# A two-layer graph network on one core: fewer middle-stage steps, small loads on ScalarE's queue, two banks in turn ahead of the second layer

## The chip, the cores and the metric

The kernel runs on one core of one Trainium2 chip. Times are device microseconds (us) of one execution; the time before is the median of three runs. One further execution was profiled, and every row shown below comes from that one.

## The reference, cut to what matters

There are 12,500 nodes with 128 features and 400,000 edges that are sorted by receiver (`dst`). Two layers each normalise the nodes, gather a row for every edge, weigh it, add it up by receiver, and add the result to the nodes.

```
h = relu(layernorm(x))
x = x + segment_sum(edge_weight * h[src], dst) @ W.T + b          # first layer
h = relu(layernorm(x))
s, v = h[:, :32] @ W_up_s, h[:, 32:] @ W_up_v                      # scalars and vectors
w0..w3 = split(silu(silu(edge_attr_8 @ A1 + b1) @ A2 + b2) @ A3)   # an MLP over the edges
m = [s*y_s*w0, (v . y_v)*w3, s*y_v*w1, v*y_s*w2]  of row src        # per edge, y = edge_attr_4
x = x + segment_sum(m, dst) / 10 @ W_out                           # second layer
```

## The kernel before, in words

The 400,000 edges are 3,125 tiles of 128 edges. Five tiles make an item (G = 5), five items a body (BODY = 5), five bodies a macro; there are 625 items, 125 bodies and 25 macros. Every engine runs its own instruction stream, written out by hand, and the streams meet at semaphores: `after(engine, turn, semaphore, value)` waits for a value and counts a turn.

**Prologue.** SyncE (SP) loads x in four parts and a tail (lines 277 and 280), then the edge data of the first macro and 43 small weight loads (294, 300), then stores the 14 groups of normalised rows to `h_table` (304), and when all have landed it raises `table_ready`. VectorE (DVE) first runs `vote_bounds` (the place of each item's window of 64 receivers is read from the sorted `dst`, and it is checked that no item spans more), then the statistics of the 14 groups (656 to 671), with `vote_order` (is `dst` sorted) after group 3 and `judge` after group 5. ScalarE (ACT) normalises each group (457). GpSimd (POOL) issues five loads of single int32 elements of `dst` (395 to 405) and the load of W (407), then fills `ones`, `iota_free`, `ident` and a large part of `agg` (414). ACT issues `d1`, the 1.5 MB copy of `dst` that is checked for order (448).

**Middle stage (first layer).** POOL gathers each tile's 128 rows from `h_table` by one indirect DMA (434). It may run five items ahead (`rows` holds 25 tiles); item k+5 waits until item k has been used (`L.used`). For each item PE multiplies the rows with a one-hot matrix that DVE builds (799) and DVE adds the sums into a window of `agg` (783). After the items named in `STEPS[0]`, a *step* finishes 128 receivers: ACT stages their sums, PE multiplies with W (1028, 1029), DVE adds x and takes the statistics (813 to 826), ACT normalises, PE transposes and multiplies with W_up (1023, 1034), and SP stores 128 rows of `x_table` (315) and of `up_table` (320). `turn` on PE and `copy_turned` on ACT transpose the edge data of the next macro.

**Second layer.** POOL gathers from `up_table`; at its start it also issues the first edge features (420, 422). Ahead of its first item PE and ACT run a chain: six rounds of `turn` (989 to 992, 980) that write one bank, `b_turn`, each emptied by `copy_turned` (446) before the next round; four rounds of `hidden1` (999) that write one bank, `b_mlp`, each emptied by `silu_hidden1` (512); then `hidden2` (1005), `edge_weights` (1016), and the messages. DVE's `mix` of both halves of item k (881, 884) is what lets POOL gather item k+5.

Of the kernel before, what the change touches and what calls it, by code (L numbers as in the profile page):

```python
# [6 lines left out]
P = 128  # L7
G = 5
# [17 lines left out]
def build_gnn(nc, x, src, dst, ea4, ea8, ew, W0, b, Wus, Wuv, A1, b1, A2, b2, A3, Wos, Wov, out):  # L26
# [30 lines left out]
    PREPS = M + 1  # L57
    STEPS = ((0, 2, 4), (0, 3))
    NSTS = tuple(len(of) for of in STEPS)
# [8 lines left out]
    with ExitStack() as ctx:  # L68
# [203 lines left out]
        def _(sp):  # L272
# [121 lines left out]
        def _(pool):  # L394
            pool.dma_start(small_i[0:P - 1, 1:2], dst.rearrange("(r c) -> r c", r=P)[1:P, 0:1],
                           allow_slow_non_contiguous=True).then_inc(bounds_in, 16)
            edges = dst.rearrange("(r i e) -> r i e", i=BODY, e=G * P)
            bases = dst.rearrange("(a i e) -> a i e", a=1, e=G * P)
            pool.dma_start(raw_bases, bases[:, :, 0], allow_slow_non_contiguous=True).then_inc(bounds_in, 16)
            pool.wait_ge(bounds_zeroed, 1)  # L400
            pool.dma_start(raw_bounds[:, 0:BODY], edges[:, :, 0], allow_slow_non_contiguous=True
                           ).then_inc(bounds_in, 16)
            pool.dma_start(raw_bounds[0:NBODY - 1, BODY:BODY + 3], edges[1:NBODY, 0:3, 0],
                           allow_slow_non_contiguous=True).then_inc(bounds_in, 16)
            pool.dma_start(raw_bounds[:, BODY + 3:2 * BODY + 3], edges[:, :, G * P - 1],
                           allow_slow_non_contiguous=True).then_inc(bounds_in, 16)
            pool.dma_start(w_t[:, :], W0).then_inc(w_t_in, 16)
            nc.gpsimd.memset(ones[:, :], 1.0).then_inc(consts, 1)
# [35 lines left out]
        def _(act):  # L444
            def copy(to, of, **k):
                return nc.scalar.activation(to, of, ACT.Copy, **k)  # L446

            act.dma_start(d1, dst.rearrange("(r c) -> r c", r=P)).then_inc(order_in, 16)
# [21 lines left out]

            def copy_turned(L, p, macro, r):

                at = (macro % 2) * MT
                after(act, act_turn, L.turned, L.rounds * (L.preps_before(p) + macro) + r + 2)
                if r >= 2:
                    last = copy(ef_t[:, 4 * (r - 2):4 * (r - 1), ds((macro % 2) * MP, MP)],
                                b_turn[:, 0:4 * MP].rearrange("p (b q) -> p b q", b=4))
                else:
                    tables = [[src_t[:, :], dst_t[:, :], w_edge[:, :] if L.n == 0 else y_edge[:, 0]],
                              [y_edge[:, 1], y_edge[:, 2], y_edge[:, 3]]][r]  # L480
                    for i, table in enumerate(tables):
                        last = copy(table[:, ds(at, MT)], b_turn[:, MT * i:MT * (i + 1)])
                last.then_inc(L.turned_out, 1)
# [23 lines left out]

            def silu_hidden1(L, r, n, n_before):

# [4 lines left out]
                    [:, 2 * r:2 * r + 2],  # L514
                    b_mlp[:, 0:2 * 16 * BODY * PAIRS].rearrange("p (e b q) -> p e b q", e=2, b=16), ACT.Silu,
                    bias=b1_col[:, 0:1]).then_inc(L.mlp_out, 1)
# [30 lines left out]
            for L in layers:  # L547
# [4 lines left out]
                with act.Fori(0, passes) as p:  # L552
# [11 lines left out]
                    if L.n == 1:  # L564
                        for r in range(1, L.rounds):
                            copy_turned(L, p, 0, r)
                        tables_stand(L, p, 0)
                        for r in range(4):
                            silu_hidden1(L, r, 0, done + r)
                        after(act, act_turn, table_ready, 2)  # L570
                        silu_hidden2(L, 0, done + 4)
# [60 lines left out]
        def _(dve):  # L632
# [82 lines left out]
            for i, (a, z) in enumerate(X_PARTS):  # L715
                dve.wait_ge(x_in[i], 16 if z < NBG else 32)
                for t in range(a, z):
                    row_stats(t, t, GB * t)
                    if t:
                        row_scales(t - 1, GB * (t - 1))  # L720
                    if t == 3:
                        vote_order()
                    if t == 5:
                        judge()
# [233 lines left out]
        def _(pe):  # L958
# [8 lines left out]

            def turn(L, p, macro, r):


                prep = L.preps_before(p) + macro
                after(pe, pe_turn, L.turned_out, L.rounds * prep + r + 1)
                after(pe, pe_turn, L.floats, prep + 1)
                if r == 2:
                    after(pe, pe_turn, L.ef_in, 16 * 2 * PAIRS * (prep + 1))
                if r >= 2:
                    for i in range(4):
                        e = 4 * (r - 2) + i
                        of = raw_ef[:, e, :, :].rearrange("p k w -> p (k w)")
                        last = mm(b_turn[:, MP * i:MP * (i + 1)], of, ident[0:MP, 0:MP], start=True, stop=True)  # L980
                else:
# [3 lines left out]
                    for i, edges in enumerate(of):  # L985
                        is_dst = (r, i) == (0, 1)
                        to = b_turn[:, MT * i:MT * (i + 1)]
                        if is_dst:
# [5 lines left out]

            def hidden1(L, r, n, n_before):

                pe.wait_ge(L.mlp_out, n_before + 1)
                for i in range(2):
                    last = mm(b_mlp[:, 16 * BODY * PAIRS * i:16 * BODY * PAIRS * (i + 1)], a1_blocks[:, 2 * r + i, :],  # L999
                              ef_t[:, :, ds((n % (2 * CH)) * BODY * PAIRS, BODY * PAIRS)], start=True, stop=True)  # L1000
# [44 lines left out]
            for L in layers:  # L1045
# [4 lines left out]
                with pe.Fori(0, passes) as p:  # L1050
# [9 lines left out]
                    for r in range(L.rounds):  # L1060
                        if L.n == 1 and r in (0, 2):
                            pe.wait_ge((first_ea, None, first_ef)[r], (16, None, 2 * PAIRS * 16)[r])
                        turn(L, p, 0, r)
                    if L.n == 1:
                        pe.wait_ge(L.turned_out, L.rounds * (L.preps_before(p) + 1) + 1)
                        for r in range(4):
                            hidden1(L, r, 0, done + r)
                        hidden2(L, 0, 0, done + 4)
# [106 lines left out]
```

## Time and profile before

| | us |
|---|---|
| median of 3 runs (7944.02 to 7950.56) | 7947.44 |
| the profiled execution's own time | 7950.36 |
| its span, first to last instruction | 7948.6 |
| busy: PE | 5971.6 (75%) |
| busy: POOL | 5946.0 (75%) |
| busy: DVE | 4211.5 (53%) |
| busy: ACT | 3376.1 (42%) |

The profiled execution lies 2.92 us above the median of the runs. POOL's busy time is the time in which it prepares gathers; DMA issues of SP and ACT are not counted as busy. Matmuls are pipelined and their ends are modelled.

### The profile page before, as it was taken

How to read it: one execution, taken by the hardware profiler on the slowest of the kernel's cores; microseconds unless marked ns; L12 is line 12 of the kernel's file. 1: busy time of each engine (PE TensorE's matmuls, PEld its weight loads, DVE VectorE, ACT ScalarE, POOL GpSimd, SP SyncE). 2: the span in 40 equal slices, each digit the busy share in tenths (PEclk: the TensorE clock that was granted, in tenths of full speed). 3: DMA queues.
4: the chain of work that ended last, by engine and by line, in shares of the span. 5: the costliest groups of instructions: out<-in, count | busy, mean ns of one | idle time of the engine just before them, and what ended most of it. 6: DMA issues, size and time to landing. Idle time of an engine off the chain costs nothing.

```text
span 7948.6 us, 172079 instructions
## 1 busy us (share of the span) xinstructions
PE 5971.6 (75%) x30832; PEld 5112.7 (64%) x30832; DVE 4211.5 (53%) x14894; ACT 3376.1 (42%) x10847; POOL 5946.0 (75%) x6271
## 2 busy tenths in 40 slices
PE   3666666666666666666689899889988998999898
PEld 3555555555555555555567778777777877777777
DVE  5333333333333333333356666667666766666676
ACT  2111111111111111111157677767767776777676
POOL 5777777777777777777767777777777777777777
PEclk9999999999999999999999999999999999999999
DMA  4222222222222222222222222222222222222222
GB/s 115 66 67 66 65 66 66 66 66 67 66 66 66 67 66 66 66 67 66 67 64 69 68 66 66 71 66 67 66 71 66 67 69 68 67 66 71 67 66 69
DMA packets 485359, 540.68 MB, mean 68 GB/s; under 512 B 187023, under 2 KB 378921, under 8 KB 485056
## 3 DMA queue, kind: packets, MB, share of 16 engines
q0 software_dynamic: 200896, 410.98, 19.9%
q1 hardware_dynamic: 284144, 126.59, 5.8%
q10 hardware_dynamic: 144, 1.60, 0.1%
q14 instruction: 167, 1.37, 0.1%
q8 instruction: 8, 0.13, 0.0%
HBM read 466.38 MB, written 72.26 MB: 68 GB/s over the span
## 4 chain that ended last, share of the span: by engine, by line
POOL 39%; issue 27%; PE 23%; ACT 4%; DMA 2%; POOLq 2%; ACTq 2%; DVE 1%; DVEq 0%
POOL rows L434 39%; PE bank L1101 7%; PE bank L1016 4%; PE bank L999 4%; PE bank L1005 3%; ACT arena L446 2%; DMA rows<-up_table,picks 2%; POOLq L237 1%; PE bank L980 1%; PE bank L992 1%; PE bank L1041 1%; ACTq L446 1%; ACT scratch L521 1%; ACT arena L512 1%; PE bank L1089 0%
## 5 line engine op out<-in xcount | busy, mean ns | idle before, releaser
L434 POOL DMA_INDIRECT rows<-h_table,picks x3125 | 2966.1, 949 | 1012.6 <-issue 1010.7
L434 POOL DMA_INDIRECT rows<-up_table,picks x3125 | 2955.2, 946 | 975.2 <-issue 921.6
L446 ACT ACTIVATE arena<-rows,arena 128x128 f32<-128x128 f32 x6250 | 1784.1, 363 | 40.0 <-issue 12.4
L1101 PEld LDWEIGHTS bank<-hot,scratch 128*128 128x128 f32 x12500 | 1647.4, 200 | 238.6 <-DVE scratch L884 100.6
L1101 PE MATMUL bank<-hot,scratch 128*128 128x64 f32 x12500 | 1621.5, 279 | 44.4 <-DVE scratch L884 44.1
L1089 PE MATMUL bank<-hot,rows 128*128 128x64 f32 x6250 | 1424.8, 415 | 297.3 <-DMA rows<-h_table,picks 269.9
L1089 PEld LDWEIGHTS bank<-hot,rows 128*128 128x128 f32 x6250 | 1395.1, 331 | 332.1 <-issue 260.7
L870 DVE TENSOR_REDUCE arena<-arena 128x64 f32<-128x192 f32 x1250 | 534.6, 428 | 902.4 <-ACT arena L446 888.3
L1016 PE MATMUL bank<-a_pair,scratch 128*128 128x256 f32 (+1 forms) x3756 | 998.9, 376 | 0.0
L783 DVE TENSOR_TENSOR agg<-bank,agg 128x64 f32 x626 | 140.9, 225 | 1533.5 <-PE bank L1089 1533.4
L799 DVE TENSOR_SCALAR hot<-iota_free,dst_t,w_edge 128x64 f32<-128x64 f32 x3130 | 784.1, 339 | 115.0 <-issue 69.7
L1028 PE MATMUL bank<-w_t,scratch 128*128 128x128 f32 x752 | 299.1, 501 | 686.9 <-ACT scratch L446 686.9
L881 DVE TENSOR_TENSOR scratch<-arena,bank 128x384 f32<-128x384 f32 x1250 | 805.7, 645 | 0.7 <-PE bank L1016 0.7
L859 DVE TENSOR_TENSOR arena<-rows,bank 128x128 f32<-128x128 f32 x2500 | 684.3, 316 | 168.9 <-DMA rows<-up_table,picks 166.8
L999 PE MATMUL bank<-arena,a_blocks 128*128 (+1 forms) x2016 | 567.6, 407 | 265.5 <-ACT scratch L521 260.8
L446 ACT ACTIVATE scratch<-agg 128x128 f32 (+1 forms) x627 | 220.5, 352 | 1229.2 <-DVE agg L783 1096.3
L1034 PE MATMUL bank<-w_up,scratch 128*128 128x128 f32 x754 | 288.8, 487 | 538.3 <-DVE scratch L806 536.9
L1028 PEld LDWEIGHTS bank<-w_t,scratch 128*128 128x128 f32 x752 | 188.3, 311 | 757.7 <-ACT scratch L446 757.7
L1016 PEld LDWEIGHTS bank<-a_pair,scratch 128*128 128x128 f32 x3756 | 645.8, 200 | 35.6 <-issue 0.6
L512 ACT ACTIVATE arena<-bank,b_col 128x480 f32 (+1 forms) x504 | 560.3, 1112 | 244.3 <-PE bank L999 240.9
L446 ACT ACTIVATE picks<-src_t 128x5 int32 (+1 forms) x1255 | 255.1, 204 | 833.5 <-DMA rows<-h_table,picks 520.3
L1034 PEld LDWEIGHTS bank<-w_up,scratch 128*128 128x128 f32 x754 | 188.7, 311 | 638.1 <-issue 637.4
(128 smaller groups left out, 5377.2 us busy)
## 6 DMA issues: line engine op xcount, KB each, us to landing
rows<-h_table,picks POOLq DMA_INDIRECT x3125
rows<-up_table,picks POOLq DMA_INDIRECT x3125
up_table<-scratch SPq DMA_DIRECT2D x377, 64.0 KB
x_table<-scratch SPq DMA_DIRECT2D x376, 64.0 KB
scratch<-x_table SPq DMA_DIRECT2D x251, 64.0 KB
out_dram<-arena SPq DMA_DIRECT2D x251, 64.0 KB
arena<-in_edge_attr_dram SPq DMA_DIRECT2D x156, 100.0 KB
arena<-in_edge_attr_dram SPq DMA_DIRECT2D x26, 250.0 KB
```

Source lines behind the costliest of these rows:

```text
L434: pool.indirect_dma_start(out=rows[:, s, :], out_offset=None, in_=L.table[:, :], in_offset=bass.IndirectOffsetOnAxis(ap=picks[:, s:s + 1], ...
L446: return nc.scalar.activation(to, of, ACT.Copy, **k)
L512: nc.scalar.activation(hid1[:, ds((n % 2) * BODY * PAIRS, BODY * PAIRS), :].rearrange("p q (b e) -> p e b q", e=NE8) [:, 2 * r:2 * r + 2], ...
L799: last = v.tensor_scalar(hot[:, THIRD[j], t, :], iota_free[:, :], dst_t[:, ds(col + t, 1)], w_edge[:, ds(col + t, 1)], ALU.is_equal, ALU.mult)
L859: last = v.tensor_tensor(scaled[g][:, :, :, 5 + i, :].rearrange("p c k u -> p k c u"), rows[:, G * j + a:G * j + z, :].rearrange("p k (c u ...
L870: v.tensor_reduce(scaled[g][:, 0, :, 4, :], scaled[g][:, 1, :, 5:8, :].rearrange("p k i u -> p k u i"), axis=AX.X, op=ALU.add).then_inc(L. ...
L881: v.tensor_tensor(msg[g][:, :, 1:4, :], four[:, :, 1:4, :], wts[:, 0].unsqueeze(2).to_broadcast([P, 2 * (z - a), 3, MUL]), ALU.mult)
L999: last = mm(b_mlp[:, 16 * BODY * PAIRS * i:16 * BODY * PAIRS * (i + 1)], a1_blocks[:, 2 * r + i, :], ef_t[:, :, ds((n % (2 * CH)) * BODY * ...
L1016: last = mm(to[:, :, 64 * (2 * q - a):64 * (2 * q - a + k)], hid2[:, THIRD[j], q, :], a3_pair[:, :].rearrange("p (h x) -> p h x", h=2)[:, ...
L1028: mm(b_lin, sums_st, w_t[:, :], start=True, stop=False)
L1089: last = mm(b_sums[j][:, 0:W], rows[:, G * j + t, :], hot[:, third, t, :], start=t == 0, stop=t == G - 1)
L1101: last = mm(b_sums[j][:, W * half:W * (half + 1)], msg[g][:, 2 * k + half, :, :].rearrange("p c u -> p (c u)"), hot[:, third, a + k, :], s ...
```

## The change

Three edits. (1) The middle stage's steps come after items 1 and 4 of five in place of 0, 2 and 4: 250 of them in place of 375; the address of a step's `up_table` store is worked out from the distance to the step before. (2) The five loads of single elements, and W, are issued by ACT in place of POOL: the small ones first, then `d1`, then W. `vote_bounds` no longer waits for `d1`; what needs `d1` is a function `compare`, run after group 1; `vote_order` comes after group 4 and `judge` after group 6. (3) Ahead of the second layer's first item the rounds of `turn` and of `hidden1` write two banks in turn, and PE waits for the round before the last one to be emptied.

```
-    STEPS = ((0, 2, 4), (0, 3))
+    STEPS = ((1, 4), (0, 3))
...
-                        store_up(t, block_at(item if q == 0 else item - 1))
+                        store_up(t, block_at(item + 1 - (j - steps[q - 1]) % BODY))
...  (ScalarE; the same lines leave GpSimd, where all counted on bounds_in)
+            act.dma_start(small_i[0:P - 1, 1:2], ...).then_inc(order_in, 16)
+            act.dma_start(raw_bases, bases[:, :, 0], ...).then_inc(bounds_in, 16)
+            act.wait_ge(bounds_zeroed, 1)
+            act.dma_start(raw_bounds[:, 0:BODY], edges[:, :, 0], ...).then_inc(bounds_in, 16)
+            act.dma_start(raw_bounds[0:NBODY - 1, BODY:BODY + 3], edges[1:NBODY, 0:3, 0], ...
+            act.dma_start(raw_bounds[:, BODY + 3:2 * BODY + 3], edges[:, :, G * P - 1], ...
             act.dma_start(d1, dst.rearrange("(r c) -> r c", r=P)).then_inc(order_in, 16)
+            act.dma_start(w_t[:, :], W0).then_inc(w_t_in, 16)
...  (VectorE)
-                dve.wait_ge(order_in, 16)
-                dve.wait_ge(bounds_in, 80)
-                v.tensor_tensor(small[0:P - 1, 1:2], d1[0:P - 1, C1 - 1:C1], small_i[0:P - 1, 1:2], ALU.is_gt)
+                dve.wait_ge(bounds_in, 64)
...
-                v.tensor_tensor(falls, d1[:, 0:C1 - 1], d1[:, 1:C1], ALU.subtract).then_inc(fallen, 1)
+            def compare():
+                dve.wait_ge(order_in, 32)
+                v.tensor_tensor(falls, d1[:, 0:C1 - 1], d1[:, 1:C1], ALU.subtract).then_inc(fallen, 1)
+                link(v.tensor_tensor(small[0:P - 1, 1:2], d1[0:P - 1, C1 - 1:C1], small_i[0:P - 1, 1:2], ALU.is_gt))
...  (ScalarE, second layer's first item: copy_turned; silu_hidden1 alike with b_mlp)
+                of_bank = other if other is not None and r % 2 else b_turn
...  (PE: turn, hidden1; other = bank[2])
-                after(pe, pe_turn, L.turned_out, L.rounds * prep + r + 1)
+                to_bank = (other if r % 2 else b_turn) if other is not None else b_turn
+                after(pe, pe_turn, L.turned_out, L.rounds * prep + (r + 1 if other is None else max(r, 1)))
...
-                pe.wait_ge(L.mlp_out, n_before + 1)
+                pe.wait_ge(L.mlp_out, n_before + (1 if other is None or r == 0 else 0))
+                to_bank = other if other is not None and r % 2 else b_mlp
```

## Rows read from the trace of the kernel before

**Rows 1.** Page, costliest groups: line, engine, op, count | busy, mean ns | idle, releaser.
```profile
L434 POOL DMA_INDIRECT rows<-h_table,picks x3125 | 2966.1, 949 | 1012.6 <-issue 1010.7
L434 POOL DMA_INDIRECT rows<-up_table,picks x3125 | 2955.2, 946 | 975.2 <-issue 921.6
...
L1089 PE MATMUL bank<-hot,rows 128*128 128x64 f32 x6250 | 1424.8, 415 | 297.3 <-DMA rows<-h_table,picks 269.9
```

**Rows 2.** Timeline of POOL: start, us, engine, line, operation [idle before, releaser].
```profile
80.27 1.06 POOL L434 DMA_INDIRECT rows<-h_table,picks  x1 [60.63 <-issue]
...
4016.38 1.03 POOL L434 DMA_INDIRECT rows<-up_table,picks  x1 [11.82 <-issue]
...
4046.52 0.95 POOL L434 DMA_INDIRECT rows<-up_table,picks  x1 [0.30 <-issue]
4054.59 0.94 POOL L434 DMA_INDIRECT rows<-up_table,picks  x1 [7.13 <-ACT picks L446]
...
4099.94 0.94 POOL L434 DMA_INDIRECT rows<-up_table,picks  x1 [1.91 <-DVE scratch L884]
...
4122.20 0.95 POOL L434 DMA_INDIRECT rows<-up_table,picks  x1 [1.76 <-DVE scratch L884]
...
7934.09 0.94 POOL L434 DMA_INDIRECT rows<-up_table,picks  x1 [0.30 <-issue]
```

**Rows 3.** Timeline of the second layer's first item, PE and ACT.
```profile
4018.53 0.28 ACT L446 ACTIVATE arena<-bank 128x125 f32<-128x125 f32 x1
...
4022.12 1.96 PE L980 MATMUL bank<-ident,arena 75*128 75x75 f32 x8 [1.28 <-ACT arena L446]
...
4033.18 1.96 PE L999 MATMUL bank<-arena,a_blocks 128*128 128x240 f32 x4 [0.68 <-ACT arena L446]
...
4035.18 1.09 ACT L512 ACTIVATE arena<-bank,b_col 128x480 f32<-128x480 f32 x1 [0.67 <-PE bank L999]
...
4045.76 1.65 PE L1005 MATMUL bank<-arena,a_pair 128*128 128x384 f32 x2 [1.18 <-ACT arena L512]
```

**Rows 4.** View of line 422, POOL's first edge features: min/median/max, and landing.
```profile
L422 POOL DMA_DIRECT2D arena<-in_edge_attr_dram x6: 953/954/1036, 3998.9 to 4003.6; - x6
...
DMA to landing us min/median/max: 4.4/4.9/5.1
```

**Rows 5.** Windows view of PE: stretch, its length, busy (x), granted clock, DMA.
```profile
4047.00:4052.00 5.00, 4.33 (x10) 1.00 0.08 21
```

**Rows 6.** Timeline a few items later, the same matmuls of line 999.
```profile
4057.63 0.98 PE L999 MATMUL bank<-arena,a_blocks 128*128 x4
```

**Rows 7.** Timeline of the prologue: SP's and POOL's issues, DVE, ACT.
```profile
5.96 1.68 POOL L405 DMA_DIRECT2D scratch<-in_dst_dram  x1
...
17.45 0.16 DVE L678 TENSOR_TENSOR small<-rows,small_i 127x1 f32<-127x1 int32 x1 [13.62 <-DMA scratch<-in_dst_dram]
...
20.93 3.41 DVE L693 TENSOR_TENSOR agg<-rows 128x3124 int32<-128x3124 int32 x1
24.25 1.44 DVE L656 BATCH_NORM_STATS2 stats<-arena 128x6 f32<-128x128 f32 x7
25.28 6.03 SPq L280 DMA_DIRECT2D arena<-in_x_dram  x1
...
54.16 19.71 SPq L304 DMA_DIRECT2D h_table<-agg  x14
...
67.01 5.47 ACT L457 ACTIVATE agg<-arena,scales 128x128 f32<-128x128 f32 x14
```

**Rows 8.** Windows: stretch, length, busy of PE, PEld, DVE, ACT, POOL; clock, DMA share, GB/s.
```profile
7.00:14.00 7.00, 0.00 (x0) 0.00 (x0) 0.00 (x0) 0.00 (x0) 6.91 (x6) 1.00 1.31 102
14.00:34.00 20.00, 0.00 (x0) 0.00 (x0) 15.62 (x76) 5.08 (x15) 5.63 (x1) 1.00 1.06 284
...
55.00:78.00 23.00, 3.07 (x10) 2.35 (x10) 14.43 (x89) 18.69 (x58) 0.00 (x0) 1.00 0.99 279
```

**Rows 9.** View of line 304, the stores of h_table: from issue to landing.
```profile
DMA to landing us min/median/max: 3.1/6.2/6.3
```

More of the change, by code:

```diff
@@ L394, in _ @@
         def _(pool):
[L395 to L407, printed above, removed]
             nc.gpsimd.memset(ones[:, :], 1.0).then_inc(consts, 1)
@@ L469, in _, with copy_turned @@
             passes = act.value_load(small_i[0:1, 0:1], min_val=1, max_val=PASSES)
-            def copy_turned(L, p, macro, r):
+            def copy_turned(L, p, macro, r, other=None):
                 at = (macro % 2) * MT
+                of_bank = other if other is not None and r % 2 else b_turn
                 after(act, act_turn, L.turned, L.rounds * (L.preps_before(p) + macro) + r + 2)
@@ L481, in copy_turned @@
                     for i, table in enumerate(tables):
-                        last = copy(table[:, ds(at, MT)], b_turn[:, MT * i:MT * (i + 1)])
+                        last = copy(table[:, ds(at, MT)], of_bank[:, MT * i:MT * (i + 1)])
                 last.then_inc(L.turned_out, 1)
@@ L514, in silu_hidden1 @@
                     [:, 2 * r:2 * r + 2],
-                    b_mlp[:, 0:2 * 16 * BODY * PAIRS].rearrange("p (e b q) -> p e b q", e=2, b=16), ACT.Silu,
+                    (other if other is not None and r % 2 else b_mlp)[:, 0:2 * 16 * BODY * PAIRS].rearrange("p (e b q) -> p e b q", e=2, b=16), ACT.Silu,
                     bias=b1_col[:, 0:1]).then_inc(L.mlp_out, 1)
@@ L720, in _ @@
                         row_scales(t - 1, GB * (t - 1))
-                    if t == 3:
+                    if t == 1:
+                        compare()
+                    if t == 4:
                         vote_order()
-                    if t == 5:
+                    if t == 6:
                         judge()
@@ L966, in _, with turn @@
             passes = pe.value_load(small_i[0:1, 0:1], min_val=1, max_val=PASSES)
-            def turn(L, p, macro, r):
+            def turn(L, p, macro, r, other=None):
                 prep = L.preps_before(p) + macro
-                after(pe, pe_turn, L.turned_out, L.rounds * prep + r + 1)
+                to_bank = (other if r % 2 else b_turn) if other is not None else b_turn
+                after(pe, pe_turn, L.turned_out, L.rounds * prep + (r + 1 if other is None else max(r, 1)))
                 after(pe, pe_turn, L.floats, prep + 1)
@@ L979, in turn @@
                         of = raw_ef[:, e, :, :].rearrange("p k w -> p (k w)")
-                        last = mm(b_turn[:, MP * i:MP * (i + 1)], of, ident[0:MP, 0:MP], start=True, stop=True)
+                        last = mm(to_bank[:, MP * i:MP * (i + 1)], of, ident[0:MP, 0:MP], start=True, stop=True)
                 else:
@@ L993, in turn, with hidden1 @@
                 last.then_inc(L.turned, 1)
[L995 to L997 removed]
+            def hidden1(L, r, n, n_before, other=None):
+                pe.wait_ge(L.mlp_out, n_before + (1 if other is None or r == 0 else 0))
+                to_bank = other if other is not None and r % 2 else b_mlp
                 for i in range(2):
[L999 removed]
+                    last = mm(to_bank[:, 16 * BODY * PAIRS * i:16 * BODY * PAIRS * (i + 1)], a1_blocks[:, 2 * r + i, :],
                               ef_t[:, :, ds((n % (2 * CH)) * BODY * PAIRS, BODY * PAIRS)], start=True, stop=True)
@@ L1062, in _ @@
                             pe.wait_ge((first_ea, None, first_ef)[r], (16, None, 2 * PAIRS * 16)[r])
-                        turn(L, p, 0, r)
+                        turn(L, p, 0, r, bank[2] if L.n == 1 else None)
                     if L.n == 1:
@@ L1066, in _ @@
                         for r in range(4):
-                            hidden1(L, r, 0, done + r)
+                            hidden1(L, r, 0, done + r, bank[2])
                         hidden2(L, 0, 0, done + 4)
```

21 lines of the change are left out of this document (16 added, 5 removed).

## The prediction

> **What bounds the kernel now.** I read the page's costliest groups first. POOL's gathers are there twice, once for each layer: 3,125 of 949 ns and 3,125 of 946 ns, and nearly all idle time before them is put down to POOL's own issue [rows 1]. A gather of the second layer costs 0.946 us, and 0.305 us go by before the next (975.2 us of idle time, less the 11.82 us before the first gather and the stalls named below, over 3,124). So two stages of some 3,910 us each go at the pace of POOL, 1.25 us a tile. In the middle stage PE waits for POOL: 269.9 of the 297.3 us that PE idled before its matmuls with the gathered rows were ended by a gather's DMA [rows 1].
>
> Then I read POOL's timeline for what lies outside that pace. The first gather of the first layer starts at 80.27 us, the first of the second layer at 4016.38, the last at 7934.09, some 14 us before the end of the span [rows 2]. In the second layer POOL stalls five times: 7.13 us of idle time at 4054.59, which is 6.83 over its usual 0.30, and four more from 4099.94 to 4122.20 with 1.91, 1.57, 1.08 and 1.76 us, or 5.1 over the usual (first and last shown). Together 11.95 us [rows 2]. After that the timeline shows no stall to the end. So a change that leaves POOL's pace alone can win only ahead of 80.27, at the switch of layers, in these 11.95 us, and in the tail.
>
> **Two banks in turn.** Removed are waits; the instructions stay. Before, each round of `turn` and of `hidden1` waits until ACT has emptied the one bank. The four rounds with edge features start at 4022.12, the first `hidden1` at 4033.18: 11.06 us for four rounds of 1.96 us of matmuls [rows 3]. The first `hidden2` starts at 4045.76, so that four `hidden1` rounds take 12.58 us, 3.15 each: 1.96 of PE, 1.09 of ACT and the hand-overs [rows 3].
>
> After, round 2 needs only round 0 emptied, which the copy starting at 4018.53 ends at 4018.81. I let PE start 0.3 us later, at 4019.1, since round 1 then lies beside ACT's copies of round 0. Its data stands by then: POOL's six loads of edge features are issued by 4004.6 and land in 5.1 us at most [rows 4]. Four rounds back to back, with 0.1 us between them, take 8.2 us, and the last copy and its hand-overs 0.7: `hidden1` starts at 4028.0, 5.2 us sooner. Four `hidden1` rounds then take 4 x 1.96, 0.3 of gaps, and once 1.09 and hand-overs of 0.15, or 9.4 in place of 12.6: 3.2 us sooner. Together 8.4 us at PE's slow level.
>
> But PE may rise to its full clock in that stretch. The four matmuls of line 999 took 1.96 us here and 0.98 at 4057.63, the lower and the upper of its two levels (1.2 and 2.4 GHz; the column of the granted clock reads 1.00 for both, so I go by durations) [rows 3, 6]. The rise before came at about 4052, after five microseconds in which PE was busy for 4.33 [rows 5]; before that it had idled a third of every round. After the change PE has no such idle time from 4019.1 to 4027.3. If it rises there, the last two `turn` rounds win some 2 us more, and `hidden1` goes at the pace of ACT, 4 x 1.15 and one round of 0.98, 5.6 us in place of 9.4. The first item's messages then come about 14 us sooner.
>
> What is this worth? POOL's stall is the place where item 5's gather waits for item 0's messages, and the four later ones are items that wait because the consumers are still late from this start. Without stalls POOL would take all 25 tiles it may run ahead by 4047.6, 4016.38 plus 25 x 1.25; item 0 at 8.4 us sooner than 4054.59 is ready at 4046.2, ahead of that. So POOL wins as much as the consumers come forward, up to 11.95: at least 8.4, at most 11.95. I take 11.0, near the upper end, as the rise is what the nearest row shows, with something left for a body in which PE falls back. Nothing is late next: the switch to 4016.38 and the tail stay as they are.
>
> **Steps at two of five.** 125 of 375 steps go, each with its matmuls (1028, 1029, 1023, 1034), some ten DVE and ACT instructions and two stores on SP. All of them lie beside POOL's gathers, and PE, which issues most, still waits for gathers [rows 1]; a step does not delay POOL, which has five items, 31 us, in hand. What could move is the pace of the gathers themselves: they took 949 ns in this stage and 946 in the other, 9.4 us over 3,125 [rows 1]. If all of that came from DVE's steps, a third of it, 3.1 us, goes; if none, nothing. The building of the one-hot matrices stays and keeps DVE busy more than the steps do, so I take 1. If the cover were gone, a step would stand in the way of its item; here fewer do. The step after item 4 of the last body stays, so the chain to 4016.38 is as it was.
>
> **Small loads first on ScalarE's queue.** This moves seven DMAs. POOL's queue loses six, and its `memset` of `agg` comes sooner, which nothing waits for before 69 us. ACT has nothing to do before the first `Sqrt` after 24.25, so its issue time is covered. Before, the last small load was issued at 5.96 and DVE could start only at 17.45 [rows 7]. From there DVE's work goes ahead of ACT's normalising, which ends at 72.48. But POOL does not wait for that. SP's x loads hold its queue until 31.31 (25.28 and 6.03), the edge data and 43 weight loads until 54.16, and only then do the 14 stores of `h_table` begin [rows 7]. From 55 to 78 they keep the DMA engines busy all the time (share 0.99, 279 GB/s) [rows 8], and a store takes 6.2 us to land where one alone takes 3.1 [rows 9]. DVE and ACT have slack: from the landing V of the small loads, the path over DVE takes 3.48 (17.45 to 20.93), 48.23 (24.25 to 72.48), 3.58 for `compare`, 3.1 for the last store and 0.3 to the gather, V + 58.7. It passes 80.27 only from V = 21.6. If the small loads come sooner, 80.27 stays.
>
> What could move 80.27 is the end of SP's x loads. In the 7 us from 7 to 14, while the small loads ran, the DMA moved 102 GB/s in place of some 280 [rows 8]: they cost 7 x (1 - 102/279) = 4.4 us of the engines' time. No row shows such loads on ACT's queue. If they cost nothing there, SP is free 4.4 us sooner; if twice as much, 4.4 later. I take 0, since the same elements cross the same engines ahead of the same x.
>
> **The sum.** 7950.36 - 11.0 - 1.0 + 0 = 7938.4 by the profiled execution. It lies 2.92 above the median of the runs; by that, 7935.4. I say 7936.
>
> **The rivals.** *The small loads land late (slower).* On ACT's queue they share the engines with x from the start. If the engines that carry them give x its turn between single elements, the last one lands only when x is through. Place: DVE's first wait; it decides from V = 21.6, and outweighs the 12 us of gain from V = 33.6. The DMA is full until 34 [rows 8]; with a landing of 3.1 after that, V = 37 gives a first gather at 95.8, 15.5 later: 7953.9, by the median 7951. At V = 27 it is 7943.8, by the median 7941. For it: DVE takes nothing before V, as the wait is first in its program. Against: the loads are issued first, and on POOL's queue, issued from 1.3 on, they were through by 17.45. A rule of the Trainium skill speaks for it: in "DMA: Bandwidth & Descriptors", in the section on why a DMA increments its semaphore by 16, a load from SP or ACT is spread over the largest number of engines up to 16 that divides its outer dimension, so 127 rows go on one engine and 125 on five, the lowest-numbered ones, and these would carry more elements than each of sixteen. No row shown here tests that for these loads. Chance 0.20, most of it between V = 22 and 33.
>
> *The prologue gains.* The small loads cost the engines less on ACT's queue, and SP's stores start up to 4.4 us sooner: 7934.0, by the median 7931. For it: 4.4 us of full DMA time is there to be won. Against: x, `d1` and the elements are the same. Chance 0.12.
>
> *The stall does not go with the first item.* If item 5 waits for something that this does not bring forward (the row puts the first stall down to ACT's picks [rows 2]), only the steps' 1 us is left: 7949.4, by the median 7946.5. Against: the four later stalls are put down to DVE's messages of line 884. Chance 0.08.
>
> **How the numbers follow.** Forecast 0.60 and the three rivals 0.40. The forecast's own range, with 8.4 to 11.95, 0 to 3.1 and half of the 4.4 either way, is 7930 to 7941 by the median. For 8 in 10 I go from 7930, which takes in the second rival, to 7947, which takes in the third and the late loads up to V = 32. A difference of 0.2%, 15.9 us, is about what a measurement of this kernel tells from no change. Faster than 7931.5 needs the second rival's gain and all of the 11.95, or more than I see in the rows: 0.14. Slower than 7963.3 needs late loads and nothing from the banks: 0.04. The rest, 0.82, is within.
>
> **What would show it.** Banks: the first `hidden2` at about 15 to 21 us after the second layer's first gather in place of 29.4, and POOL's idle time at the 26th gather at 0.30. If the 26th still waits, the third rival holds; if line 999 takes 0.98 from the start of the rounds, the rise came. Steps: the middle stage's mean gather between 946 and 949 ns. Small loads: DVE's first operation on `raw_bounds`, before 17 us or after 22; the first gather at 80, and the first store of `h_table` at 54. The prediction is wrong if the first gather moves by more than 5 us, or if new stalls of POOL appear after the first macro.

## The result, and the profile after

The kernel after takes 7928.03 us, the median of 12 runs (7926.46 to 7928.88); before took 7947.22 beside it (7943.08 to 7954.36, 12 runs). The ratio is 0.9972, 95% interval 0.9964 to 0.998. The forecast was 7936, its range 7930 to 7947: the gain is 19 us where 11 were forecast, and the time lies under the range. The profiled execution took 7926.46, its span 7924.7, which is 23.9 us under the span before. On two of the chips used, the runs of before fell in two groups some 8 us apart, so that differences of a few us between single executions, of which every profile below is one, can be chance in kernels with the small loads on GpSimd's queue.

By the starts of the gathers the spans divide as follows (us). The *period* is the mean distance from one gather's start to the next in a stage, differences over 1.4 us left out.

| stretch | before | after | difference | forecast |
|---|---|---|---|---|
| start to first gather | 80.27 | 88.21 | +7.94 | 0 |
| middle stage, first to last gather | 3917.05 | 3903.61 | -13.44 | -1.0 |
| (its period, ns) | 1253.86 | 1249.49 | -4.37 | |
| last gather of it to first of the second layer | 19.06 | 18.13 | -0.93 | 0 |
| POOL's stalls in the second layer | 11.94 | 0.47 | -11.47 | -11.0 |
| the rest of the second layer | 3905.77 | 3899.93 | -5.84 | 0 |
| (its period, ns) | 1250.25 | 1248.38 | -1.87 | |
| behind the last gather | 14.51 | 14.35 | -0.16 | 0 |

The differences add up to -23.90. Three rows are far from their forecast: the prologue lost 7.94 where nothing was forecast, and the gathers themselves became quicker in both layers, by 13.44 and 5.84 where 1.0 and nothing were. The page's costliest groups show the latter; they stand against [rows 1], where the same groups had 949 and 946 ns:

```profile
L421 POOL DMA_INDIRECT rows<-h_table,picks x3125 | 2952.5, 945 | 1028.0 <-issue 1025.0
L421 POOL DMA_INDIRECT rows<-up_table,picks x3125 | 2948.8, 944 | 963.4 <-issue 923.7
```

The idle time before the gathers shows the banks: 963.4 us in the second layer where it was 975.2. POOL's timeline answers to [rows 2]. Between the rows at 4011.34 and 7910.35 only one gather waited longer than usual, by 0.48 us:

```profile
88.21 1.15 POOL L421 DMA_INDIRECT rows<-h_table,picks  x1 [76.03 <-issue]
...
3991.82 0.94 POOL L421 DMA_INDIRECT rows<-h_table,picks  x1 [0.31 <-issue]
...
4009.95 1.09 POOL L421 DMA_INDIRECT rows<-up_table,picks  x1 [10.95 <-issue]
...
4110.46 0.94 POOL L421 DMA_INDIRECT rows<-up_table,picks  x1 [0.78 <-DVE scratch L891]
...
7910.35 0.95 POOL L421 DMA_INDIRECT rows<-up_table,picks  x1 [0.30 <-issue]
```

The second layer's first item, PE's timeline (against [rows 3]; line 988 is `turn`, 1008 `hidden1`, 1014 `hidden2`; xcount runs over several rounds where nothing lay between them):

```profile
4013.88 7.08 PE L988 MATMUL bank<-ident,arena 75*128 75x75 f32 x32 [1.15 <-ACT arena L433]
4021.63 6.49 PE L1008 MATMUL bank<-arena,a_blocks 128*128 128x240 f32 x16 [0.68 <-ACT arena L433]
4029.30 0.91 PE L1014 MATMUL bank<-arena,a_pair 128*128 128x384 f32 x2 [1.18 <-ACT arena L514]
```

The four `turn` rounds take 7.75 us to the first `hidden1` where they took 11.06, and the `hidden1` rounds 7.67 to the first `hidden2` where they took 12.58. `hidden2` starts 19.35 us after the layer's first gather; before it was 29.38. Its first two matmuls take 0.91 us where they took 1.65: PE's clock had risen by then.

The prologue, timeline of ACT's queue, DVE and SP (against [rows 7]):

```profile
0.80 0.55 ACTq L435 DMA_DIRECT2D small_i<-in_dst_dram  x1
1.38 0.86 ACTq L439 DMA_DIRECT2D scratch<-in_dst_dram  x1
2.28 4.75 ACTq L441 DMA_DIRECT2D scratch<-in_dst_dram  x1
7.06 8.41 ACTq L443 DMA_DIRECT2D scratch<-in_dst_dram  x1
15.50 6.49 ACTq L445 DMA_DIRECT2D scratch<-in_dst_dram  x1
...
28.80 1.28 ACT L452 ACT_TABLE_LOAD   x1 [28.66 <-issue]
...
30.65 0.17 DVE L679 TENSOR_SCALAR scratch<-scratch 125x8 f32<-125x8 int32 x1 [26.83 <-DMA scratch<-in_dst_dram]
...
32.15 1.45 DVE L658 BATCH_NORM_STATS2 stats<-arena 128x6 f32<-128x128 f32 x7
...
49.53 34.59 SPq L304 DMA_DIRECT2D h_table<-agg  x14
...
78.26 5.47 ACT L458 ACTIVATE agg<-arena,scales 128x128 f32<-128x128 f32 x14
```

The small loads land at 30.65, where DVE's first vote operation ends a wait of 26.83 us. An issue on ACT's queue, 0.55 us for the first, takes up to 8.41 while x is loaded, so ACT is not free until 28.80. SP's stores begin sooner than before (49.53 against 54.16) but now wait for the normalising, which ends at 83.73. The windows view shows that the stores no longer fill the DMA (0.99 before, [rows 8]):

```profile
55.00:78.00 23.00, 0.00 (x0) 0.00 (x0) 20.10 (x141) 22.22 (x63) 0.00 (x0) 1.00 0.56 165
```

So DVE and ACT set the first gather, as in the rival of the late loads.

### The profile page after: what moved, and what is told of

Its sections match the earlier page's. It is cut to its first block, busy times and chain, and to the rows that moved or that the text cites. A ratio compares the mean times of both kernels' runs of the same rounds, so it can differ in the third digit from the quotient of the medians.

```text
span 7924.7 us, 163073 instructions
## 1 busy us (share of the span) xinstructions
PE 5686.1 (72%) x29957; PEld 4908.7 (62%) x29957; DVE 3998.6 (50%) x13894; ACT 3243.0 (41%) x10347; POOL 5919.1 (75%) x6265
## 4 chain that ended last, share of the span: by engine, by line
POOL 39%; issue 27%; PE 22%; ACT 4%; DMA 3%; POOLq 2%; ACTq 2%; DVE 2%; DVEq 0%
POOL rows L421 39%; PE bank L1110 7%; PE bank L1025 4%; PE bank L1008 4%; PE bank L1014 3%; ACT arena L433 2%; DMA rows<-up_table,picks 2%; POOLq L237 1%; PE bank L988 1%; PE bank L1050 1%; PE bank L1000 1%; ACTq L433 1%; ACT scratch L523 1%; ACT arena L514 0%; DMA rows<-h_table,picks 0%
## 5 line engine op out<-in xcount | busy, mean ns | idle before, releaser
L421 POOL DMA_INDIRECT rows<-up_table,picks x3125 | 2948.8, 944 | 963.4 <-issue 923.7
L1098 PE MATMUL bank<-hot,rows 128*128 128x64 f32 x6250 | 1444.2, 419 | 977.1 <-DMA rows<-h_table,picks 977.1
L1014 PE MATMUL bank<-arena,a_pair 128*128 (+1 forms) x1254 | 568.9, 537 | 31.3 <-ACT arena L514 13.7
L1008 PEld LDWEIGHTS bank<-arena,a_blocks 128*128 128x128 f32 x2016 | 371.1, 205 | 303.0 <-issue 166.4
L433 ACT ACTIVATE scratch<-agg 128x128 f32 (+1 forms) x502 | 181.4, 361 | 851.2 <-DVE agg L790 755.8
L1037 PE MATMUL bank<-w_t,scratch 128*128 128x128 f32 x502 | 199.8, 502 | 456.6 <-ACT scratch L433 456.6
L1043 PE MATMUL bank<-w_up,scratch 128*128 128x128 f32 x504 | 193.3, 487 | 358.2 <-DVE scratch L813 358.2
```

Source lines behind the costliest of these rows:

```text
L421: pool.indirect_dma_start(out=rows[:, s, :], out_offset=None, in_=L.table[:, :], in_offset=bass.IndirectOffsetOnAxis(ap=picks[:, s:s + 1], ...
L1008: last = mm(to_bank[:, 16 * BODY * PAIRS * i:16 * BODY * PAIRS * (i + 1)], a1_blocks[:, 2 * r + i, :], ef_t[:, :, ds((n % (2 * CH)) * BODY ...
L1014: mm(b_mlp[:, 0:PAIRS * P].rearrange("p (q e) -> p q e", q=PAIRS), a2_pair[:, :], hid1[:, ds((n % 2) * BODY * PAIRS + PAIRS * j, PAIRS), : ...
L1098: last = mm(b_sums[j][:, 0:W], rows[:, G * j + t, :], hot[:, third, t, :], start=t == 0, stop=t == G - 1)
```

## The experiments

Theory at the start: the pace follows from where GpSimd's direct loads are issued, and the late start from the small loads sharing DMA engines with x. Rivals: the pace is the chip or the run; it comes from the steps; it comes from where the loop stands in GpSimd's program; the small loads take 30 us by themselves.

**Before, once more.**

> The kernel before, profiled once more on the chip that runs the parts. In the profile of the changed kernel a gather was 4.3 ns shorter in the middle stage (949.1 to 944.8 ns) and 2.1 ns shorter in the second layer (945.7 to 943.6), where no instruction of the steady part was edited. Theory A (chips or runs differ): the gathers of this run are shorter than 949.1 and 945.7 ns too, by about 2 ns in both stages. Theory B (the change did it): 949 and 946 ns again, first gather at 80.3 us, stalls of 12 us.

7954.84 us in one run; first gather 80.31, periods 1254.65 and 1250.40 ns. The slow pace of before comes back, on the chip on which the small loads alone (below) run at the quick one; it is not the chip. This execution was slower than each of the 25 unprofiled runs of before beside it (7942.44 to 7952.49), so differences against it come out large.

**The steps alone.**

```
+    STEPS = ((1, 4), (0, 3))     # and store_up's address; nothing else of the change
```

> Only the steps at two of five. Theory B1 (fewer steps make the gathers beside them shorter): the middle stage's mean gather falls from 949 ns by 2 to 4 ns, 6 to 13 us, and the second layer's stays as in the kernel before of the same chip; first gather 80.3 us, stalls 12 us; 7934 to 7941 us. Theory B2 (what shortens the gathers is GpSimd's program, which lost six DMA issues): no change beyond 1 us, 7946 to 7948. My prediction's term was 1 us, 3.1 at most.

7947.83 us, ratio 0.9998 (0.9989 to 1.0008). Periods 1251.97 and 1250.42 ns: 2.7 ns less than in the run above in the middle stage, which is 8.4 us over 3,124 gathers (5.9 against the profile of before at the head of this document), and nothing in the second layer. The median lies only 1.3 us under that of before beside it (7949.11), and the interval takes in no change.

**The banks alone.**

```
+ turn(L, p, 0, r, bank[2] if L.n == 1 else None)     # PE and ACT, with hidden1 and silu_hidden1
```

> Only the two banks in turn. The theory of the prediction: POOL's stalls in the second layer fall from 12 us to 0 to 4, first gather and pace as before: 7935 to 7939 us. The rival (the 26th gather waits for something else): stalls stay near 12 us, 7946 to 7948.

7936.34 us beside 7949.11, ratio 0.9982 (0.9972 to 0.9992). POOL's stalls sum to 0.31 us, the periods are those of before (1254.69 and 1250.43). The banks give all that was forecast of them.

**The small loads alone.**

```
-            pool.dma_start(...)    # the five loads of single elements and W
+            act.dma_start(...)     # with compare() apart from vote_bounds()
```

> Only the small loads on ScalarE's queue, with the comparison of dst moved. The rival of late loads: DVE's first use of them near 30.6 us as in the changed kernel, the first gather near 88.2 in place of 80.3, 7953 to 7956 us if the pace of the gathers stays. Theory B2 (GpSimd's program sets the pace): both stages' gathers 2 to 4 ns shorter, so 12 to 19 us back: 7936 to 7944.

7942.43 us beside 7949.11, ratio 0.9992 (0.9983 to 1.0002). First gather 89.03, but periods 1249.53 and 1248.48 ns, with all 375 steps in place. The page's two groups of gathers:

```profile
L421 POOL DMA_INDIRECT rows<-h_table,picks x3125 | 2952.5, 945 | 1029.0 <-issue 1028.1
L421 POOL DMA_INDIRECT rows<-up_table,picks x3125 | 2949.3, 944 | 974.3 <-issue 929.7
```

These are the durations of the whole change. Against before once more, this part alone loses 8.72 us at the start and wins 16.0 and 6.0 in the two stages (5.12 and 1.92 ns over 3,124); against the first profile of before, 13.5 and 5.5. By the medians it wins 6.7 us in all, and the three parts alone add up to 1.3 + 12.8 + 6.7 = 20.8 us, near the 19.2 of the change. Its 1249.53 with three steps of five is the 1249.49 of the whole change with two: in the traces, fewer steps quicken the gathers only while these are slow.

**The change without its loads.**

```
+ steps and banks of the change; the loads as before
```

> The change without its third part: the small loads and W stay on GpSimd's queue as before. Theory A (moving GpSimd's direct loads is what quickens its gathers): first gather at 80.3 us, no stalls at the start of the second layer (under 1 us), mean period of the gathers 1252.0 ns in the middle stage and 1250.4 in the second layer, time 7933 to 7936 us beside 7928 of the whole change. Rival B (the quicker second layer comes from the three parts together): the second layer's period is 1248.4 ns here too, and the time is 7922 to 7926.

The trace is as the first theory has it, by which moving GpSimd's loads quickens the gathers: first gather 80.32, stalls 0.15, periods 1251.68 and 1250.22 ns. The median is not: 7942.10 us beside 7954.93, ratio 0.9987 (0.9977 to 0.9996). Eight of ten runs lie at 7942 to 7943 and two at 7931 and 7934; the profiled execution took 7930.85, so what the other eight spend their time on stays open. The median is 12.8 us under before, what the banks won alone: here too the timed runs show nothing of the steps.

**VectorE's statistics ahead of the small loads.**

```
+ for t in range(6): deviation(t)                  # ScalarE: six square roots ahead
+ norm(t); deviation(t + 6)                        # then in turn
+ row_stats(0..5) first; vote_bounds() after group 6, compare 7, vote_order 8, judge 10
```

> The whole change, but VectorE no longer waits for the small loads first: it takes the statistics of six groups as their x lands, ScalarE takes those six square roots in a row, and the four votes come after groups 6, 7, 8 and 10. If the late first gather (88.21 us) is due only to VectorE's first wait: ScalarE's last normalising ends near 71 us, SP's stores, begun at 49.5, take 26 us of full DMA again, the first gather starts at 75 to 77 us, the pace is unchanged (1249.5 and 1248.4 ns), and the time is 7914 to 7917 us. Rival (ScalarE's issue of the small loads, busy until 28.8 us, or the landing of x sets the start as much as the wait): first gather at 82 us or later, time 7921 or more.

7923.50 us, ratio 0.9965 (0.9952 to 0.9977), first gather 84.76: the rival's side of 82. Part of the reason is in my order, as ACT's timeline shows; each square root of a group six ahead stands before the next normalising on ACT's queue and waits for DVE's statistics, 9.4 us in five waits (three shown). The rival has its part too: DVE was through with six groups' statistics at 25.4 and then stood idle 5.27 us, to 30.66, for the square roots of ACT, whose issues had ended only at 29.10. How the delay divides between the two was not tested:

```profile
31.20 2.80 ACT L459 ACTIVATE agg<-arena,scales 128x128 f32<-128x128 f32 x7
34.95 0.21 ACT L453 ACTIVATE deviations<-spread 128x7 f32<-128x7 f32 x1 [0.94 <-DVE spread L667]
...
44.82 0.21 ACT L453 ACTIVATE deviations<-spread 128x7 f32<-128x7 f32 x1 [3.20 <-DVE spread L667]
...
51.38 0.21 ACT L453 ACTIVATE deviations<-spread 128x7 f32<-128x7 f32 x1 [3.65 <-DVE spread L667]
```

**x held until the small loads have landed.**

```
+            sp.wait_ge(bounds_in, 64)     # ahead of SP's loads of x
```

> The whole change, with SP's loads of x held until the four small loads of the bounds have landed; a diagnosis, not a better kernel. If the small loads are late because they share the DMA engines packet by packet with x: they land at 9 to 12 us, VectorE's first vote operation runs then, ScalarE's issues end before 15 us, and x is through some 10 us later than it was. Rival (some 2,400 packets of 4 bytes on few engines take that long by themselves): the first vote operation still runs at 25 to 31 us and x comes 25 us or more later, with a first gather past 105.

The small loads land at 7.7 us, sooner even than expected, and ACT's issues end at 7.1 (timeline of ACT's queue, DVE, SP and POOL):

```profile
2.27 1.17 ACTq L442 DMA_DIRECT2D scratch<-in_dst_dram  x1
3.48 0.99 ACTq L444 DMA_DIRECT2D scratch<-in_dst_dram  x1
4.50 0.98 ACTq L446 DMA_DIRECT2D scratch<-in_dst_dram  x1
...
7.72 4.49 DVE L680 TENSOR_SCALAR scratch<-scratch 125x8 f32<-125x8 int32 x1 [3.90 <-DMA scratch<-in_dst_dram]
...
54.34 19.72 SPq L305 DMA_DIRECT2D h_table<-agg  x14
...
80.12 1.15 POOL L422 DMA_INDIRECT rows<-h_table,picks  x1 [67.94 <-issue]
```

So sharing with x is the cause of the late landing. In the kernel after, the trace's DMA records have some 40 packets of 4 bytes per us on ACT's queue beside 138 packets of 2 KB of x from 8 to 11 us. 138 over sixteen engines is 8.6 each, and 40 is 8.6 on 4.6 engines: as it would be packet for packet on about five. From 16 to 19 us it is 7 or 8 packets per us beside 129 to 141 of x, as on one engine. Between such stretches the small packets come in bursts of up to 372 per us, which this reading leaves unexplained. The rule cited in the prediction (the Trainium skill, "DMA: Bandwidth & Descriptors", "Why a DMA increments its semaphore by 16 and not by 1") puts 125 rows on five engines and 127 on one. Another rule of the Trainium skill ("DMA: Bandwidth & Descriptors", "SWDGE vs HWDGE vs iDMA") has an engine take its queues round-robin. The rates of the two stretches agree with these rules; the records do not name the engine. Though SP is through with x 5.4 us later (31.55 against 26.16), the time is 7921.31 in one run, 6.7 under the median of the whole change: the first gather is back at 80.12, with SP's stores from 54.34 as the last thing ahead of it, as in before. (The first vote operation takes 4.49 us here and 0.17 in the kernel after; no run looks into that.)

**Six more instructions in GpSimd's program.**

```
+ the fill of agg in seven pieces
```

> The whole change, with six more instructions in GpSimd's program ahead of its loops that are not DMAs: the fill of agg in seven pieces. Theory A1 (the pace depends on where the loop stands in GpSimd's program): with the six places filled again the period is back at about 1250.4 ns in the second layer and 1252 in the middle stage. Theory A2 (it depends on the direct DMAs that GpSimd's queue has had): the periods stay at 1248.4 and 1249.5 ns. The first gather stays at 88 us under both.

7930.63 us in one run, periods 1249.82 and 1248.76 ns, within 0.4 of the whole change: the place of the loop in the program is not it.

**Which loads do it.** Each of these puts a load on GpSimd's queue in the kernel after.

```
e9:   + pool.dma_start(w_t[:, :], W0)                             # 128 rows of 512 bytes
e10:  + the five loads of single elements
e12:  + pool.dma_start(small_i[0:P - 1, 1:2], dst...)             # 127 single elements
e13:  + pool.dma_start(scratch[:, 1000:1001], dst...[:, 0:1])     # 128 single elements
e14:  e12 + pool.dma_start(small_i[P - 1:P, 1:2], dst...[0:1])    # 127, then 1
e16:  + pool.dma_start(w_t[0:125, :], W0[0:125, :])               # 125 rows of 512 bytes
e17:  + e12's load, at the switch of layers
```

> The whole change, with W alone (one load of 128 rows of 512 bytes) back on GpSimd's queue. If any direct load ahead of the gathers slows them for the rest of the run, the periods go back to about 1251.7 and 1250.2 ns, as where all six stay there. If it is the loads of single elements (127, 125 and 124 rows, and 625 elements in one row) that do it, the periods stay at 1249.5 to 1250.0 and 1248.4 to 1248.8. First gather at 87 to 89 us under both.

> The whole change, with the five loads of single elements back on GpSimd's queue and W kept on ScalarE's. If they are what slows the gathers: 1251.7 and 1250.2 ns. If it is W or the number of six: near 1249.5 and 1248.4. Where the first gather is set by SP's stores again, as before, it is at 80 to 81 us under both; the time is 7929 to 7934 us by the first and 7921 to 7924 by the second.

> The whole change, with one load of 127 single elements back on GpSimd's queue. If a load whose rows do not come out even over the 16 DMA engines is enough to slow the gathers: periods of 1250.5 to 1252 and 1249.5 to 1250.4 ns. If only the larger ones do (625 elements, or 125 rows of several), the periods stay at 1249.5 to 1250.0 and 1248.4 to 1248.8 ns. First gather at 87 to 89 us under both.

> The whole change, with one added load on GpSimd's queue: 128 single elements, one to each partition (into a place that nothing reads). With 127 the gathers went to 1251.25 and 1250.23 ns for the rest of the run. If it was that 127 does not come out even over 16 engines, the periods stay at 1249.5 to 1250.0 and 1248.4 to 1248.8 ns. If it is single elements of 4 bytes (W's 128 rows of 512 bytes did nothing), they go to 1251 to 1252 and 1250.2 to 1250.5. First gather at 87 to 90 us under both.

> The whole change, with the load of 127 single elements back on GpSimd's queue and a load of one more element behind it, so that 128 elements have gone through the queue. If the slow pace is a matter of where the 127 left the queue off and the one fills it up: back to 1249.5 to 1250.0 and 1248.4 to 1248.8 ns. If any load of single elements, or any uneven one, sets the pace: 1251 to 1252 and 1250.2 to 1250.5 ns.

> The whole change, with the first 125 of W's 128 rows (512 bytes each) loaded on GpSimd's queue and the other three on ScalarE's. All 128 rows there left the pace as it was. If any load whose rows do not come out even over 16 engines slows the gathers: 1251.0 to 1251.7 ns in the middle stage and 1250.2 to 1250.5 in the second layer. If it takes single elements as well as an uneven number: 1249.5 to 1250.0 and 1248.4 to 1248.8 ns.

> The whole change, with one added load of 127 single elements on GpSimd's queue at the switch of layers, ahead of its edge features (its result is read by nothing). If such a load slows all gathers that come after it: 1249.5 to 1250.0 ns in the middle stage and 1250.2 to 1250.5 in the second layer. If it matters only ahead of the first gather, or the loads of edge features behind it undo it: 1249.5 to 1250.0 and 1248.4 to 1248.8 ns.

| load on GpSimd's queue | middle stage, ns | second layer, ns | first gather, us | one run, us |
|---|---|---|---|---|
| none (after) | 1249.49 | 1248.38 | 88.21 | 7926.46 |
| e9: 128 rows of 512 B | 1249.84 | 1248.48 | 89.15 | 7929.48 |
| e13: 128 elements | 1249.58 | 1248.62 | 89.35 | 7928.67 |
| e17: 127 elements, at the switch | 1249.82 | 1248.41 | 88.71 | 7928.01 |
| e12: 127 elements | 1251.25 | 1250.23 | 87.87 | 7937.22 |
| e14: 127 elements and 1 | 1251.50 | 1250.40 | 88.06 | 7938.15 |
| e16: 125 rows of 512 B | 1251.23 | 1250.25 | 89.16 | 7940.32 |
| e10: all five of single elements | 1251.51 | 1250.45 | 80.38 | 7930.84 |

There are two levels and nothing between them. e9 and e16 differ in three of W's rows, which e16 leaves on ACT's queue: 128 rows leave the quick level, 125 bring the slow one. The lines view of POOL for 128 elements (e13), and then for 127 (e12):

```profile
L424 POOL DMA_INDIRECT rows<-h_table,picks x3125 | 2952.8, 945 | 1027.8 <-issue 1023.5 <-PE bank L1102 4.0 <-ACT picks L436 0.3
L424 POOL DMA_INDIRECT rows<-up_table,picks x3125 | 2949.6, 944 | 962.9 <-issue 924.2 <-DVE scratch L895 33.2 <-ACT picks L436 5.5
```

```profile
L424 POOL DMA_INDIRECT rows<-h_table,picks x3125 | 2958.2, 947 | 1026.1 <-issue 1021.8 <-PE bank L1100 4.0 <-ACT picks L436 0.3
L424 POOL DMA_INDIRECT rows<-up_table,picks x3125 | 2955.1, 946 | 963.0 <-issue 924.9 <-DVE scratch L893 31.4 <-ACT picks L436 6.7
```

One load of 0.7 us, issued at 1.33 us, lengthens the period of 6,250 gathers, the last of them 7.9 ms later, by 1.7 and 1.6 ns with 127 or 125 rows; with 128 it does nothing, whether the rows are 4 or 512 bytes. Whether it is that 127 and 125 do not come out even over 16, or that they are fewer than 128, no run tells: none loads 64 or 112 rows. One more element behind the 127 does not mend it. At the switch of layers, ahead of the edge features, the same load does nothing, and nor do the 125 rows of 2 KB that are issued there in every kernel. What the load leaves behind, and why only ahead of the first gather (or whether the loads behind it at the switch undo it), stays open.

**Weights between the stores.**

```
+            sp.wait_ge(bounds_in, 64)                      # ahead of x
+                for to, of in loads[4 * t:4 * t + 4]:      # SP, behind the store of group t
+                    sp.dma_start(to, of).then_inc(w_in, 16)
```

> As the run with x held until the bounds have landed, and SP's 43 loads of weights are issued four at a time between the stores of the 14 groups in place of ahead of them all. In that run ScalarE had normalised the last group at 68.3 us, but the stores began at 54.3 and ran 26 us into the first gather at 80.12. If the stores were the last thing there: they now follow the normalising, the last one is issued near 68.5 and lands in 3 us, and the first gather starts at 72 to 75 us, 5 to 8 sooner, time 7913 to 7917. Rival (the loads between the stores hold up SP, or the same bytes crowd the same DMA engines): first gather at 78 or later, time 7919 or more.

7912.41 us (7911.42 to 7913.99, 4 runs) beside 7949.80, ratio 0.9955 (0.9939 to 0.9972), the fastest here; periods 1249.57 and 1248.56 ns. The timeline of ACT, SP and POOL shows the last stores directly behind the normalising (ending at 68.00) and the gather behind them:

```profile
62.52 5.48 ACT L458 ACTIVATE agg<-arena,scales 128x128 f32<-128x128 f32 x14
...
65.62 2.75 SPq L302 DMA_DIRECT2D h_table<-agg  x3
...
73.39 1.64 POOL L421 DMA_INDIRECT rows<-h_table,picks  x1 [61.21 <-issue]
```

**The first part of x not held.**

```
+                if i == 1:
+                    sp.wait_ge(bounds_in, 64)     # in place of the wait ahead of all four parts
```

> As the run with x held and the weights between the stores, but the first of the four parts of x is not held. There VectorE waited from 12.5 to 16.7 us for x, and the normalising behind it ended at 68.3 us. If VectorE is what sets the start: the first part (0.9 MB) lands at 7 to 8 us, the small loads 2 to 4 us later than there, so statistics begin near 11 to 14 us, and the first gather moves from 73.4 to 69 to 72 us, time 7908 to 7911. Rival (the small loads get stuck behind the first part, or the rest of x comes that much later): first gather at 73 to 78 us, time 7912 to 7916.

7913.64 us (7912.36 to 7914.44), ratio 0.9953 (0.9937 to 0.997), first gather 74.19: the rival. The small loads land at 12.15 in place of 7.79. Statistics begin at 13.64 in place of 16.39, but DVE then waits 2.01 us for the second part of x, and the normalising ends at 67.49 in place of 68.00.

## Why the prediction was wrong, point by point

**What bounds the kernel**: right as far as it went, and the place of the miss. I listed where a change can win that leaves POOL's pace alone, and never asked whether this one does. The mean of 949 ns in one stage and 946 in the other [rows 1] was a sign that a gather's duration depends on something; I asked only whether the steps were it.

**Banks (-11.0)**: 11.47 in the profile, within the bounds 8.4 to 11.95; alone, all stalls but 0.31 went. `hidden2` 19.35 us after the first gather lies in the forecast 15 to 21. The way there was another: PE's first round with edge features came 3.93 us after the first gather, not 2.7, and the rise of PE's clock came only in the last of these rounds, at about 4027.7, when PE had worked from 4013.88 on with one gap of 0.68 us. ACT's copies of the `turn` rounds start 1.71 us apart and those of the `hidden1` rounds 1.60, 1.60 and 1.32, while four matmuls of `hidden1` take 0.98 from 4039.86 on. The rise did not last: from 4031.20 to 4034.40 the granted clock reads 0.50, the lower level, after 3.3 us in which PE was busy for 1.45. But back to back the rounds are shorter than the 1.96 that one takes alone, so that 8.9 and 9.4 us were 7.75 and 7.67.

**Steps (-1.0, bounds 0 to 3.1)**: open. In the traces they win more than the upper bound while the gathers are slow: three profiled executions with three steps have 1253.86 to 1254.69 ns in the middle stage, six with two have 1251.23 to 1251.97; "a third of 9.4" supposed that the steps explain no more than the stages differ by. The timed runs do not confirm this: the steps alone are worth 1.3 us by the medians, and steps with banks no more than the banks. The profiled executions lie up to 5.7 us above the medians of their kernels with three steps and, of the two such kernels with two steps that were run ten times, 1.2 and 11.3 below; why is not known. Beside the moved loads the steps win nothing (1249.53 and 1249.49). "Between 946 and 949 ns" failed, 944.8, but by the moved loads: with them and all the steps the mean is 944.8 too.

**Small loads (0, bounds 4.4 either way)**: the step that failed most, twice. "POOL's queue loses six" was costed at nothing, and by the traces that was the largest gain of the change: 13.5 to 16.0 and 5.5 to 6.0 us of pace where they are moved alone. By the medians the small loads alone win 6.7 us with the late start counted in, where the forecast had nothing. And "the same elements cross the same engines ahead of the same x" took the order of issue for the order of service; the loads landed at 30.65, and the first gather came 7.94 us later, beyond the bound of 4.4.

**The rival of the late loads** (chance 0.20) happened. Its V + 58.7 gives 89.35 for V = 30.65, measured 88.21. But its time was not reached, some 7944.6 by the median for such V (between its 7941 at V = 27 and 7951 at 37, where its first gather should read 95.7, not 95.8), as neither it nor the forecast had a term for the pace. Without the pace, the differences of the table leave 7.94 - 0.93 - 11.47 - 0.16 = -4.6 us, or 7945.7 by the profiled execution and 7942.8 by the median: inside the range. The periods gave 13.44 and 5.84 more.

**The prologue gains** and **the stall stays**: the first is refuted as told (80.27 went up), though SP did reach the stores 4.6 us sooner; the second by 0.30 us of idle time at the 26th gather. The sign shown as mark of error, a first gather that moves by more than 5 us, came; the quicker pace was not on the list.

## What to carry to other kernels

Where one engine's pace sets the time, price every edit that touches its queue against that pace: 1.6 ns on 6,250 gathers are 10 us, more than any single stall here. Ahead of a long run of gathers on GpSimd, try loads of fewer than 128 rows on another queue: 127 and 125 rows cost pace here, 128 did not. But a load of single elements that is moved to another queue can land late beside bulk in flight (30.65 us here, 7.72 with the bulk held), so hold the bulk until it has landed. Then look for what is last next: here it was 43 weight loads ahead of the stores.

## What the runs showed of the hardware

A load of 0.7 us on GpSimd's queue can set the duration of all later gathers. By the trace's records most single gathers last some 940, 944, 947 or 952 ns. In the ten kernels of the quick pace 1,488 to 1,614 of the 6,250 are under 943; in the nine of the slow pace five at most are. Gathers near 952 (950 to 955) go with slow pace and steps together: in the middle stage there are 1,096 in before, 383 with two steps of five and nothing else changed, and in the kernels with the loads moved 67 with three steps and 40 with two.

Issues on ACT's queue, about 1 us each where x is held, took up to 8.41 us beside x in flight.

On GpSimd's queue the records of 127 elements and of 128 look alike, sixteen packets of 32 bytes and sixteen of 4. The Trainium skill ("DMA: Bandwidth & Descriptors", "Why a DMA increments its semaphore by 16 and not by 1") has the same for some direct copies issued from GpSimd: all sixteen engines, with the partitions divided by sixteen and rounded up. The trace agrees with its number, eight elements to a packet. For the 125 rows of 512 bytes the unevenness does show: fifteen packets of 4,096 bytes and one of 2,572, where 128 rows are sixteen of 4,096. 2,572 is five rows and 12 bytes, 4 for each row that is missing; if 127 elements are filled up in the same way, that would be why they look like 128, which is not shown. How this slows the gathers behind it stays open.
